# A decoder layer: one weight remainder on another engine, one combine two groups later, value matmuls in pairs

### Which function is being tuned?

```python
x = x + self_attention(layernorm(x), Wq, Wk, Wv, Wo)                 # causal, 16 heads of 16, rope
x = x + cross_attention(layernorm(x), ctx, Wq, bq, Wk, bk, Wv, bv, Wo, bo)
# soft mixture of experts
xn = rmsnorm(x, norm_gamma); sn = rmsnorm(slot_embeds, slot_norm_gamma)
logits = einsum('bnd,esd->bnes', xn, sn)
dispatch = softmax(logits, axis=1)
combine = softmax(logits.reshape(b, n, e * s), axis=-1)
slots = einsum('bnd,bnes->besd', xn, dispatch)
h = gelu(einsum('besd,edh->besh', slots, w1) + b1)                    # w1: 8 x 256 x 1024
eo = einsum('besh,ehd->besd', h, w2) + b2                             # w2: 8 x 1024 x 256
x = x + einsum('bmd,bnm->bnd', eo.reshape(b, e * s, 256), combine)
```

### Which lines change?

The subtraction that makes the w1 remainder of expert 0 is taken from GpSimd in the first block and done by VectorE at the start of the second; the load of the next w1 then waits for it, and so does layer 1 of expert 0. AFTER is 3 instead of 1 for the last expert, on TensorE and VectorE. In `xa` the value units are in adjacent pairs, 0 and 1 to 8 and 9, and some score units have moved.

```diff
--- before.py
+++ after.py
@@ -368,7 +368,7 @@
 
         sa = places("v q max k back st0 xn o pv0 st1 mx0 pv1 qk st2 mx1 out st3 mx2 pv2 pv3 mx3")
         cx = places("k0 k1 k2 k3 v0 v1 v2")
-        xa = places("pv11 mx0 mx1 max back mx2 st0 mx3 st1 mx4 pv0 mx5 st2 pv1 o mx6 xn st3 pv2 mx7 q st4 pv3 mx8 st5 pv4 mx9 out qT pv5 st6 st7 mx10 mx11 st8 pv6 pv7 st9 mx12 slots pv8 mx13 st10 pv9 mx14 st11 pv10 mx15")
+        xa = places("pv11 mx0 mx1 max back mx2 st0 mx3 st1 mx4 st2 pv0 pv1 o mx5 st3 xn mx6 st4 pv2 pv3 mx7 q st5 mx8 st6 pv4 pv5 mx9 out qT st7 mx10 st8 pv6 pv7 mx11 st9 mx12 slots st10 pv8 pv9 mx13 mx14 st11 pv10 mx15")
         rt = places("xn _ _ _ dispatch _ _ moments scale _ _")
         STEPS = (-2, ROUTE + B + 1)
 
@@ -1358,11 +1358,6 @@
                 pool.wait_ge(c_xn_ready, b + 1)
                 pool.tensor_tensor(x[:, b, :], x[:, b, :], b_o[:], ALU.add).then_inc(bo_added, 1)
 
-            def leave_w1():
-                pool.wait_ge(w_rounded, W_1)
-                pool.wait_ge(c_v_made, NK * B)
-                pool.tensor_tensor(w1_lo[:], stage_1f, w1_hi[:].bitcast(F32), ALU.subtract)
-
             def scale_slots():
 
 
@@ -1376,7 +1371,7 @@
             stages([(0, [(sum_k, -1, sa["qk"]), (after_first(lambda b: s_normalise(pool, b)), -2, sa["mx2"]), (only(0, leave_context, 0), -1, sa["xn"]), (only(0, clear_c_v), -1, sa["mx3"])]),
                     (CONTEXT, [(after_first(leave_context), -1, cx["v2"])]),
                     (CROSS, [(c_normalise, -2, xa["mx15"]), (add_bias_to_x, 0, xa["max"]), (only(0, scale_slots), 0, xa["mx6"]),
-                             (only(B - 1, leave_w1), 2, xa["mx15"])])], *STEPS)
+                             ])], *STEPS)
 
 
 def experts(nc, x, ident, p, first, snT_store, xnT_hi, xnT_lo, xn_tokens, out_rows):
@@ -1456,7 +1451,7 @@
 
 
 
-        AFTER = [0] * (E - 1) + [1]
+        AFTER = [0] * (E - 1) + [3]
 
         def last(e, b):
             return e == E - 1 and b >= B - 2
@@ -1469,7 +1464,7 @@
 
                 if e >= 2:
                     sp.wait_ge(w1_split, e - 1)
-                    sp.wait_ge(w1_lost, e - 1)
+                sp.wait_ge(w1_lost, e)
                 sp.dma_start(w1_raw[:], p["w1"][e]).then_inc(w1_in, 16)
                 if e >= 2:
                     sp.wait_ge(e_ready, B * (e - 1))
@@ -1527,7 +1522,7 @@
                     pe.wait_ge(slots_rounded, DC * (e + 1))
                     if e:
                         pe.wait_ge(w1_split, e)
-                        pe.wait_ge(w1_lost, e)
+                    pe.wait_ge(w1_lost, e + 1)
                 if m >= 3:
                     pe.wait_ge(h_ready, 2 * (HC * e + m - 2))
                 elif e:
@@ -1647,7 +1642,8 @@
                 dve.tensor_tensor(flat(w2_lo), flat(w2_raw), flat(w2_hi).bitcast(F32), ALU.subtract).then_inc(w2_lost, 1)
 
             def leave_w1(e):
-                dve.wait_ge(w1_split, e)
+                if e:
+                    dve.wait_ge(w1_split, e)
                 dve.tensor_tensor(first["w1_lo"][:], w1_raw[:].rearrange("p a b -> p (a b)"),
                                   first["w1_hi"][:].bitcast(F32), ALU.subtract).then_inc(w1_lost, 1)
 
@@ -1673,6 +1669,7 @@
 
             dve.memset(eo[:, :, D:D + 1], 1.0).then_inc(cleared, 1)
             dve.memset(eo[:, :, D + 1:EW], 0.0).then_inc(cleared, 1)
+            leave_w1(0)
             leave_slots(0, 0)
             leave_slots(0, 1)
             dve.wait_ge(cleared, 3)
```

### What does the profiler show before the change?

One profiled execution on the slowest core, in us unless ns is written; L12 is line 12 of the kernel. 1 busy time (PEld: TensorE's weight loads), 2 busy tenths in 40 slices (PEclk: granted clock), 3 DMA queues, 4 the chain that ended last, 5 costly groups with the idle time before them and its releaser, 6 DMA issues.

```text
span 434.8 us, 7407 instructions; the slowest of 8 cores (429.9 to 434.8 us)
## 1 busy us (share of the span) xinstructions
PE 389.4 (90%) x2796; PEld 329.9 (76%) x2796; DVE 278.4 (64%) x525; ACT 226.7 (52%) x413; POOL 118.1 (27%) x143
## 2 busy tenths in 40 slices
PE   0767989987899999965999999999999999999895
PEld 0556868766576766643899898998998989989694
DVE  6656565666767777366656767568676586766634
ACT  3425544645244444641692855937559375593550
POOL 7642302235203000022016061160611605106330
PEclk9898989998799999995899999999999999999899
DMA  7841141140100000020222302223022230220001
GB/s 188 197 105 40 36 110 60 39 134 4 38 20 20 19 20 2 11 88 11 99 98 102 105 14 97 99 99 107 10 100 98 97 110 11 100 97 2 1 2 38
DMA packets 17415, 28.56 MB, mean 66 GB/s; under 512 B 10860, under 2 KB 13596, under 8 KB 15204
## 3 DMA queue, kind: packets, MB, share of 16 engines
q1 hardware_dynamic: 17380, 28.09, 21.9%
HBM read 24.40 MB, written 0.41 MB: 57 GB/s over the span
## 4 chain that ended last, share of the span: by engine, by line
PE 50%; POOL 1%; DVE 1%; issue 0%; ACT 0%
PE ex_p_e L1554 21%; PE ex_p_h L1539 20%; PE ex_p_c L1570 2%; PE ex_p_x L1520 2%; PE ex_p_l L1520 2%; PE ex_p_l L1502 2%; PE ex_p_l L1510 1%; POOL ex_eo_lo L1785 1%; POOL ex_eo_hi L1783 0%; DVE ex_y L1664 0%; DVE ex_eo L1660 0%; DVE ex_slots_lo L1629 0%; ACT ex_slots_hi L1734 0%; PE ex_p_c L1564 0%; DVE x_all L1671 0%
## 5 line engine op out<-in xcount | busy, mean ns | idle before, releaser
L1554 PE MATMUL ex_p_e<-ex_w_hi,ex_h_hi 128*128 128x256 f32 x256 | 72.5, 283 | 0.0
L1554 PE MATMUL ex_p_e<-ex_w_hi,ex_h_lo 128*128 128x256 f32 x256 | 71.9, 281 | 0.0
L1554 PE MATMUL ex_p_e<-ex_w_lo,ex_h_hi 128*128 128x256 f32 x256 | 71.8, 281 | 0.0
L1637 DVE TENSOR_TENSOR ex_h_lo<-ex_h,ex_h_hi 128x512 fp32r<-128x512 f32 x64 | 43.5, 698 | 26.6 <-ACT ex_h_hi L1744 26.5
L1743 ACT ACTIVATE ex_h<-ex_p_h,b 128x512 f32<-128x512 f32 x64 | 44.1, 689 | 24.8 <-PE ex_p_h L1539 18.6
L1539 PE MATMUL ex_p_h<-ex_slots_hi,w_lo 128*128 128x512 f32 x128 | 51.3, 401 | 0.0
L1539 PE MATMUL ex_p_h<-ex_slots_lo,w_hi 128*128 128x512 f32 x128 | 51.2, 400 | 0.0
L1539 PE MATMUL ex_p_h<-ex_slots_hi,w_hi 128*128 128x512 f32 x128 | 51.0, 399 | 0.0
L1554 PEld LDWEIGHTS ex_p_e<-ex_w_hi,ex_h_lo 128*128 128x128 f32 x256 | 48.3, 188 | 0.4
L1554 PEld LDWEIGHTS ex_p_e<-ex_w_hi,ex_h_hi 128*128 128x128 f32 x256 | 48.3, 189 | 0.3
L1554 PEld LDWEIGHTS ex_p_e<-ex_w_lo,ex_h_hi 128*128 128x128 f32 x256 | 48.3, 188 | 0.0
(11 more groups left out here) (275 smaller groups left out, 891.6 us busy)
## 6 DMA issues: line engine op xcount, KB each, us to landing
w_raw<-in_ffn_w_dram SPq DMA_DIRECT2D x16, 1024.0 KB, 4.9
shared<-in_ctx_t_dram SPq DMA_DIRECT2D x4, 362.0 KB, 3.7
b<-in_ffn_b_dram SPq DMA_DIRECT2D x8, 128.0 KB, 2.8
w_raw<-in_ffn_slots_dram SPq DMA_DIRECT2D x1, 1024.0 KB, 6.7
qm_hi<-s_q_hi SPq DMA_DIRECT2D x16, 50.0 KB, 2.0
qm_lo<-s_q_lo SPq DMA_DIRECT2D x16, 50.0 KB, 2.0
qm_hi<-c_q_hi SPq DMA_DIRECT2D x16, 50.0 KB, 2.0
qm_lo<-c_q_lo SPq DMA_DIRECT2D x16, 50.0 KB, 2.0
```

Of the source, the lines that this page charges most:

```text
L1554: mm = pe.matmul(p_e[b % 2][:, 0:D], a[:, m, rows], w[:, m, :], start=m == 0 and n == 0, stop=m == HC - 1 and n == 2)
L1637: dve.tensor_tensor(h_lo[:, m, :], h[:, (HC * e + m) % 3, :], h_hi[:, m, :].bitcast(F32), ALU.subtract).then_inc(h_split, 1)
```

### How long did it take before?

| | |
|---|---|
| time, median of 3 runs | 453.04 us (437.35 to 474.58) |
| the profiled execution's own time | 436.64 us |
| its span on the slowest core | 434.8 us (429.9 to 434.8 on the 8 cores) |
| TensorE (PE) busy, share of the span | 389.4 us, 90% |
| VectorE (DVE) | 278.4 us, 64% |
| ScalarE (ACT) | 226.7 us, 52% |
| GpSimd (POOL) | 118.1 us, 27% |
| granted TensorE clock, mean of the slowest core | 0.957 of full |

### Did it help?

The edit saved 3.6% of the run time.

The changed kernel takes 422.7 us (median of 4 runs, 421.96 to 425.13). The ratio to the kernel before is 0.9639, 95% interval 0.9549 to 0.9729: faster, by 3.6%.

What follows compares the result with a forecast made beforehand. TensorE was taken to bound the kernel, at 90% of the span and half of the chain of waits. Savings of 4 + 4 + 1.9 + 1.5 + 0.5 = 12 us from 437.4 gave 425.5 us, range 420 to 434.

Steps and rivals of the forecast that it cites:

- the count of switches in the cross-attention: Cross-attention: ten of twelve value units in each of four batches become pairs, so 20 switches of 0.25 to 0.4 us go.
- the clock terms: Clock savings: up to 1.8 us in the last expert, 1.5 counted, and about 0.5 us at the block boundary.
- The GpSimd operation at the boundary: Block boundary: without GpSimd's 4.49 us w1_lo, about 4.1 us leave the chain to the next TensorE matmul; counted as 4.
- the subtraction would nearly fit on VectorE in the next block: Next block: a like subtraction takes 2.29 us, and VectorE idles 2.68 us before its first slots_lo.
- The value units in pairs: Cross-attention: pairing saves 5 to 8 us if TensorE alone set the pace; 4 us counted.
- The discount for the exponentials: Cross-attention: exponentials and maxima also set the pace, so only 4 us of the 5 to 8 were counted.
- the term of 4 us: Cross-attention: the saving counted for pairing value units, out of 5 to 8 us.
- The last expert: Last expert's combine: two matmul groups, 2.8 us, cover the 1.93 us wait; 1.9 us saved, plus 1.5 counted from the clock.
- The clock at the boundary: Block boundary: a shorter stop of TensorE may also save about 0.5 us of clock.
- The way to slower: Cross-attention: twenty pairs wait 0.5 us for second exponentials, a full ring adds 0.3 each; 16 us lost, 441 us, chance 0.03.

### Why was the prediction right?

The forecast was 425.5 us, range 420 to 434, and faster; the kernel took 422.7 us, ratio 0.9639 (0.9549 to 0.9729). The outcome has no single cause. Three losses of TensorE shrank, each in another stage: a wait at the end of the first block (4.15 us), switches between two kinds of matmul in the cross-attention (4.1 us on cores of equal clock), and a stop in the last expert with the slow matmuls behind it (3.55 us). Made alone, moving the w1 remainder to VectorE gave 432.2 us (ratio 0.9871), the new list of the cross-attention 432.9 us (0.9871), the later combine 435.0 us (0.9922), against 437.8 us before. The product of the ratios is 0.967, within the interval of the whole. The three mechanisms were right; the count of switches in the cross-attention was wrong, and the clock terms were off in size.

The GpSimd operation at the boundary. The prediction said that a subtraction of 4.49 us on GpSimd held a 100x1 multiply of VectorE for 4.22 us, that the last batch's tokens hung on it, and that 4.1 us would go. TensorE's wait for them fell from 5.94 to 1.89 us. The mechanism was tested with the subtraction left on GpSimd in eight pieces: the two-input steps of VectorE then took about half a microsecond each, the wait of TensorE fell to 3.32 us and the kernel to 435.8 us (0.9941). The Trainium skill, "SBUF — State Buffer", section "SBUF: two separate sides", says that VectorE and GpSimd share one pair of ports under an exclusive lock that is kept for a whole instruction; both traces agree, with a step of 4.22 us beside one long instruction and steps of 0.45 to 0.64 us beside short ones. That the subtraction would nearly fit on VectorE in the next block held as well: 2.29 us in an idle time of 2.68.

The value units in pairs. The prediction said that 20 switches to and from the 32-column matmuls go, at 0.25 to 0.4 us each, and then counted 4 us of the 5 to 8 because the exponentials might set the pace. The count was wrong: one pair was adjacent before, and the timelines have 43 groups of value matmuls before and 28 after, 15 less. The same new order with the units of a pair held apart, 47 groups, took 75.9 us for the stage on cores with full clock, and 71.6 with the pairs. That is 4.3 us for 19 groups, so a switch cost 0.23 us, a little under the prediction's lower bound, and 15 of them are worth 3.4 us. The discount for the exponentials was not needed: TensorE's wait for them grew only from 4.2 to 4.9 us. At equal clock the stage shrank from 75.7 to 71.6 us, 4.1 us in all, with some 0.7 us that would be the moved score units. That the term of 4 us came out is luck: too many switches, at too high a price, were cut down by a discount for something that hardly happened. By the medians of the cores the stage shrank by 5.25 us; the further 1.15 us went with a higher clock in the stage, which the term did not have. Whether the change brings that clock is not shown, as the kernel with only the later combine took 76.45 us there instead of 78.0, with nothing changed up to that point. The Trainium skill, "TensorEngine Tiling (Array Packing)", section "Key Properties", says that a change of the tiling mode drains TensorE. The trace agrees with a cost at each change, since a second unit behind the first adds 0.17 us and one by itself 0.31; that the cost is a drain, no run here shows.

The last expert. The prediction said that two groups of 1.4 us cover a wait of 1.93 us for GpSimd, and that the half-speed matmuls behind it, up to 1.8 us of which it counted 1.5, come back to full clock: 3.4 us. Alone this part took 3.3 us from the expert stage by the medians and 3.7 on cores of equal clock, so the whole 1.8 was there; in the full change it was 3.55. That the clock belonged to the long stop was shown by moving the combine one group only: 0.54 us of waiting were left, the granted clock of the next 3.6 us was 1.00 instead of 0.53, and the stage lost 2.8 us with only 1.4 us less waiting.

The clock at the boundary. The prediction put 0.5 us there. By the medians, the routing behind the shorter stop took 4.9 us instead of 6.1, but the first slots and logits of the expert block took 7.5 instead of 6.5, a sum of 0.2 us. The 7.5 is not shown to come from the shorter stop: it was 7.5 with the new list alone too, where the stop had its old length, and on seven of eight cores with only the later combine. These are the windows of TensorE over both stretches together, for the kernel before, the new list alone and the full change:

```profile
198.90:211.50 12.60, 9.78 (x44) 0.61 0.31 95
```

```profile
194.50:208.10 13.60, 11.41 (x43) 0.50 0.26 88
```

```profile
190.90:203.40 12.50, 10.28 (x44) 0.61 0.28 96
```

With the new list alone all eight cores took 13.6 us at 0.50, half speed throughout, and with the full change all eight took 12.4. Up to there these two kernels differ in the w1 remainder alone, so its move gave back 1.15 us between them; made alone, it left the two stretches at 12.4 to 13.7 us on different cores. Before, five cores took 12.6 us and three 13.6. So the term lies between 0.2 and 1.15 us here, by the clock that the kernel before happened to have.

The way to slower that the prediction named, twenty waits for a second exponential and a full ring of buffers, cost 0.7 us instead of 16; ScalarE never waited for the ring. The total was forecast as 12 us and came to about 15: by the medians of 8 cores 5.25 + 4.15 + 0.2 + 3.55 = 13.15 us are placed, and another 1.0 us lies ahead of the cross-attention, where the same point came at 106.0 to 115.0 us on different cores of the kernels. With that the spans are 14.1 us apart. Whether the 1.0 us belongs to the change was not tried, and the last 1 us, between the spans of the profiled executions and the median times, is not placed. So some 3 us of the 15, this and the clock of the cross-attention, may be chance.

### What carries over to other kernels?

An idle-looking GpSimd with one long operation is not free: look for a tiny VectorE step beside it whose time is many times its like (4.22 us against 0.16 here). Either give the operation to the engine that is then idle, or cut it into pieces. Where a stop of TensorE is followed by matmuls of half the speed, price the stop with them, and put independent matmuls ahead of the wait until it is short; it need not vanish. Group matmuls of one output width, count the groups in the timeline and not in the list, and check by the wait before them that their inputs are ready in time.

### What did the runs show of the hardware?

- The holding seems to work both ways. GpSimd's eo_lo of 128x258 took 0.73 us with VectorE mostly idle and 2.67 us beside VectorE's 128x2048 subtraction (2.65 us before). The 1.9 us more are as long as TensorE's wait of 1.93 us in the last expert, so that wait would be VectorE's length and not GpSimd's work; no run took the subtraction away.
- Not every operation is held for a whole instruction. Beside GpSimd's pieces of 0.69 us a one-input VectorE step of 100x1 took its usual 0.15 us, and one of 100x256 was lengthened from 0.41 to 0.78 us. VectorE's 2.29 us subtraction was not lengthened by a GpSimd memset of 0.96 us that ran beside it.
- Cores of one execution differ in their clock at the same point: in the kernel before, two of eight cores had full clock through the cross-attention (75.7 us), one had 0.98 (77.3 us) and five had 0.96 (78.0 to 78.3 us). Differences of 2 us in a stage mean nothing until the clocks are compared.
